# Non-local attention: the weighted sums move one pair later in five groups, and GpSimd's first addition of a block waits for DVE's last sum

**Profile.** The page is one execution under the profiler, slowest core; times in us unless marked ns, Lnnn a source line. Parts: engine busy times, 40 slices in busy tenths (PEclk is TensorE's granted clock), DMA queues, the critical chain, the costliest instruction groups (busy, mean ns, idle before and its releaser), DMA issues.

```text
span 704.2 us, 11218 instructions; the slowest of 8 cores (700.7 to 704.2 us)
## 1 busy us (share of the span) xinstructions
PE 636.4 (90%) x4224; PEld 345.2 (49%) x4224; DVE 502.4 (71%) x789; ACT 359.7 (51%) x656; POOL 480.3 (68%) x249
## 2 busy tenths in 40 slices
PE   3899697867699999999999999999999999999996
PEld 1235353536476554555455554555555555555432
DVE  3378878886888676676667676777777777777553
ACT  2141313027235756575665757565565665656663
POOL 4006555557845897979779797988778887788810
PEclk9999989898567999999999999999999999999999
DMA  8021100000000000000000000000000000000000
GB/s 200 3 70 37 35 2 1 2 1 1 0 1 1 0 9 1 9 0 8 1 8 1 8 9 1 8 1 9 0 8 8 1 8 0 9 8 1 7 8 8
DMA packets 4788, 8.80 MB, mean 12 GB/s; under 512 B 1024, under 2 KB 1408, under 8 KB 4736
## 3 DMA queue, kind: packets, MB, share of 16 engines
q1 hardware_dynamic: 3584, 6.97, 4.2%
q10 hardware_dynamic: 1152, 1.13, 0.7%
HBM read 5.99 MB, written 2.10 MB: 11 GB/s over the span
## 4 chain that ended last, share of the span: by engine, by line
PE 59%; ACT 10%; DVE 7%; issue 4%; POOL 3%; ACTq 0%; POOLq 0%; DVEq 0%
PE ps L819 21%; PE ps L873 17%; PE ps L784 13%; ACT prob L944 5%; POOL acc L486 3%; DVE tmax L992 3%; PE ps L831 2%; PE ps L63 2%; PE ps L840 1%; PE ps L72 1%; ACT ph L927 1%; DVE yn L1032 1%; ACT staged L104 1%; DVE av L378 1%; PE ps L793 1%
## 5 line engine op out<-in xcount | busy, mean ns | idle before, releaser
L992 DVE TENSOR_REDUCE tmax<-ps 128x1 f32<-128x512 f32 x512 | 323.7, 684 | 125.8 <-PE ps L784 122.5
L944 ACT ACTIVATE prob<-ps 128x512 f32<-128x512 f32 x512 | 270.4, 605 | 180.6 <-PE ps L873 178.2
L740 POOL TENSOR_TENSOR sums<-prob 128x1024 f32<-128x1024 f32 x75 | 179.6, 2395 | 62.9 <-ACT prob L944 62.4
L873 PE MATMUL ps<-th,ph 100*128 100x512 f32 x512 | 219.6, 434 | 2.8 <-ACT prob L944 2.8
L784 PE MATMUL ps<-ph,th 96*128 96x512 f32 x512 | 212.7, 420 | 8.6 <-DVE av L378 3.9
L743 POOL TENSOR_TENSOR sums<-sums,prob 128x1024 f32<-128x1024 f32 x75 | 178.0, 2373 | 23.6 <-ACT prob L944 15.6
L819 PE MATMUL ps<-prob,gt 128*32 128x512 f32 x1024 | 170.2, 598 | 2.1 <-DVE sum_last L1006 1.2
L873 PEld LDWEIGHTS ps<-th,ph 100*128 100x128 f32 x512 | 96.9, 191 | 109.2 <-issue 61.9
L822 PE MATMUL ps<-sums,ones 128*32 128x512 f32 x256 | 121.9, 598 | 0.0
L784 PEld LDWEIGHTS ps<-ph,th 96*128 96x128 f32 x512 | 101.5, 199 | 28.9 <-issue 7.9
L486 POOL TENSOR_TENSOR acc<-acc,av 128x512 f32<-128x512 f32 x56 | 71.2, 1271 | 12.7 <-DVE av L378 5.4
(11 more groups left out here) (75 smaller groups left out, 463.4 us busy)
## 6 DMA issues: line engine op xcount, KB each, us to landing
xw<-in_x SPq DMA_DIRECT2D x16, 297.0 KB, 4.9
out_dram<-osb SPq DMA_DIRECT2D x16, 128.0 KB, 2.2
headsum_sel<-in_headsum_sel ACTq DMA_DIRECT2D x1, 544.0 KB, 10.1
weights<-in_weights ACTq DMA_DIRECT2D x1, 256.0 KB, 3.5
w_proj<-in_w_proj ACTq DMA_DIRECT2D x1, 128.0 KB, 9.4
ident<-in_ident ACTq DMA_DIRECT2D x1, 64.0 KB, 10.7
bias_g<-in_bias_g ACTq DMA_DIRECT2D x1, 64.0 KB, 10.8
w_out<-in_w_out ACTq DMA_DIRECT2D x1, 32.5 KB, 10.3
```

The source lines that it names most:

```text
L740: nc.gpsimd.tensor_tensor(sums[:, d], a, b, ALU.add).then_inc(four_added, 1)
L873: nc.tensor.matmul(ps[:, n % SCORE_BANKS, :], ph[j][0:KR + ROWS, t * P:(t + 1) * P], th[j][0:KR + ROWS, cols], start=True, stop=True).then ...
L944: nc.scalar.activation(prob[:, prob_slot(g, t), :], ps[:, (MT * g + t) % SCORE_BANKS, :], ACT.Exp).then_inc(exp_done, 1)
L992: nc.vector.tensor_reduce(tmax[:, m % 2, k % 4, k // 4:k // 4 + 1], ps[:, ring_bank("slot", n), :], AX_X, ALU.max).then_inc(max_free, 1)
```

**Starting point.**

| what | value |
|---|---|
| time, median of 3 runs | 705.01 us |
| time of the profiled execution | 706.16 us |
| its span, slowest core (the 8 cores: 700.7 to 704.2) | 704.2 us |
| TensorE (PE) busy | 636.4 us, 90% |
| VectorE (DVE) busy | 502.4 us, 71% |
| GpSimd (POOL) busy | 480.3 us, 68% |
| ScalarE (ACT) busy | 359.7 us, 51% |
| chain that ended last, share on PE | 59% |
| PE / DVE / ACT / POOL busy in 534 to 565 us | 30.35 / 22.46 / 18.41 / 24.97 us |
| granted TensorE clock there | 1.00 |
| first additions of two blocks in a row on GpSimd start at | 407.17 and 439.07 us |
| PE's wait for `sum_last` | 1.2 us, once |

**Computes.**

```python
g_x = _proj(x, Wg, bg).transpose(0, 2, 1)        # 4096 x 32 an image
theta_x = _proj(x, Wt, bt).transpose(0, 2, 1)    # 4096 x 32
phi_x = _proj(x, Wp, bp)                         # 32 x 4096
f = jnp.einsum('bnd,bdm->bnm', theta_x, phi_x)   # 4096 x 4096
f_div_C = jax.nn.softmax(f, axis=-1)
y = jnp.einsum('bnm,bmd->bnd', f_div_C, g_x)
y = y.transpose(0, 2, 1).reshape(b, Wg.shape[0], h, w)
W_y = jnp.einsum('od,bdhw->bohw', Ww, y) + bw[None, :, None, None]
return W_y + x
```

**Change tried.** All but one of the entries of `STEPS_AFTER` move by one or two pairs, and steps 8, 9 and 10 become one group after t = 6 of the next block. The finish of a block and the projections get other places. GpSimd's wait for DVE's last sum moves from the fifth addition of a block to the first.

```diff
         STEPS = -(-MT // 3)
-        STEPS_AFTER = {11: (0, 1), 17: (2, 3), 23: (4, 5), 29: (6, 7), MT + 3: (8, 9), MT + 7: (10,)}
-        AFTER_LAST_SUM = 4
-        AFTER_COPY = 9
-        AFTER_OUT, AFTER_NORM, AFTER_BACK, AFTER_ADD = 11, 12, 14, 15
-        AFTER_G, AFTER_G_BIAS = 20, 21
-        AFTER_PROJ, AFTER_HI = 24, (25, 26, 27, 28)
+        STEPS_AFTER = {12: (0, 1), 19: (2, 3), 25: (4, 5), 31: (6, 7), MT + 6: (8, 9, 10)}
+        AFTER_LAST_SUM = 5
+        AFTER_COPY = 6
+        AFTER_OUT, AFTER_NORM, AFTER_BACK, AFTER_ADD = 12, 12, 19, 19
+        AFTER_G, AFTER_G_BIAS = 6, 6
+        AFTER_PROJ, AFTER_HI = 22, (22, 23, 24, 25)
         SLOTS = 4 * CHUNKS
         LEAD = 8
-        AFTER_NMAX, AFTER_ROW, AFTER_ROW_COPY = SLOTS - 1 - LEAD, 27, 27
+        AFTER_NMAX, AFTER_ROW, AFTER_ROW_COPY = SLOTS - 1 - LEAD, 30, 30
...
                 for d in range(SIXES):
                     a, b, c = six(g, d)
                     n = SIXES * g + d
+                    if g >= 1 and d == 0:
+                        pool.wait_ge(last_added, g)
                     if g >= 1 and d < SIXES - 1:
                         pool.wait_ge(pv_done, STEPS * (g - 1) + 2 * d + 4)
-                    elif g >= 1:
-                        pool.wait_ge(last_added, g)
                     pool.wait_ge(exp_done, MT * g + 2 + 6 * d + 4)
                     nc.gpsimd.tensor_tensor(sums[:, d], a, b, ALU.add).then_inc(four_added, 1)
                     pool.wait_ge(exp_done, MT * g + 2 + 6 * d + 6)
```

**Effect.** Faster: a run takes 3.7% less time than it did.

The kernel after takes 678.61 us (median of 4 runs, 678.44 to 678.64), where the kernel before took 705.01. The ratio is 0.9627, with a 95% interval of 0.9604 to 0.965: 3.7% faster, some 26 us. The ratio leaves out two disturbed runs of the kernel before, of 759.72 and 716.08 us.

A forecast was written before the change was run, and what follows sets the result against it. TensorE was taken to set the pace in the attention blocks (busy 30.35 of 31 us), so only its losses count. Gains and loss of 6 + 8 + 1 - 1 = 14 us, perhaps a little more, gave 690 us, likely 685 to 699.

The forecast's parts named there:

- One seam less per block: Between scores and weighted sums: joining step 10 to steps 8 and 9 saves 0.4 us, 15 times: 6 us.
- The transpose back: Two pairs behind the sum, it waits for DVE's normalization; moved to t = 19 the wait should vanish: 8 us.
- The tail: After the last scores, steps 6 and 7 cover part of step 10's 1.2 us wait for DVE's last sum: 1 us.
- DVE's last sum may hold up step 10: Behind one more maximum, the sum may delay step 10 by 0.1 to 0.2 us in some blocks: 1 us lost.
- GpSimd's late start: GpSimd's first addition waits for DVE's last sum, starting perhaps 1 to 2 us late; expected to be absorbed in the block.
- The ring of waits: GpSimd's late sums make TensorE, DVE and GpSimd wait for each other, over 1 us a block beyond savings: about 712 us.
- The small pieces now beside a group may give a little more: Small pieces of work placed beside a group of weighted sums might add a little gain; no size given.

**Why the prediction was right and where it failed.**

The forecast was 690 us, with 685 to 699 as the range; the kernel took 678.6, so the gain of 26 us is nearly twice the 14 forecast. The direction was right and the size was not, and one of the reasons was wrong.

**The main cause.** TensorE sets the pace of the attention blocks, and the change takes away the places where it waited for a short piece of another engine that stood too late in that engine's own list. In the order of size:

- DVE's normalization, 9.2 us. It stood behind the maximum of a pair that TensorE issues only after a whole group of weighted sums. With it moved alone, one place earlier, the kernel before took 696.5 us instead of 705.7.
- One weighted-sum step no longer a group of its own, about 6 us. Split off again in the kernel after, behind t = 8, it cost 6.3 us: in a block of the second image 0.32 us for entering and leaving the group and 0.28 for a wait on DVE's last sum, in a block of the first 0.27 in all. In the kernel before it was 0.45 us a block, a wait of 0.14 among it.
- ScalarE's copy of the sums, 4.8 us. With it moved alone, from after the exponential of t = 9 to that of t = 7, the kernel before took 700.9 us instead of 705.7.
- The places of ScalarE's four copies of the second image's projection and of the row of maxima, 3.9 us. Undone in the kernel after, it took 682.6 us, and only the blocks of the first image got longer.

These sum to 24 of the 26 us, though they were measured on two different kernels and need not add up. The distances between TensorE's starts account for the whole. A block of the second image got 1.48 us shorter: 0.67 at the transposes, 0.45 at the joined step and 0.34 at the projection. A block of the first image got another 0.74 shorter, at the row of maxima and the scores beside the projection of the second image. With 1.3 us in the last stretch that makes about 26 us. So the other moves, of the first groups and of g's projection, brought nothing that these distances show; none of them was run alone.

**One seam less per block (forecast 6 us): right in size.** The forecast read 0.4 us a block off one step's surroundings (0.35 and 0.1, so rather 0.45). They held two things: the step began 0.46 us after the last matmul, 0.14 more than the 0.32 of other groups, because DVE's last sum ended only at 407.40 us. In every block in which this sum held the step up, the step started 0.15 us after the sum's end, as here at 407.55. A bare seam is 0.32 us. Joining the step to the two before it took both away. That a wait was in the sum without being named as one, and left the sum right, is luck.

**The transpose back (forecast 8 us): the size nearly right, the reason wrong.** The forecast said that the transposes stood too near behind the sum for which the normalization is needed, and that a whole group of sums between them would hide it. But a whole group already lay between the projection and the transposes in the kernel before: the projection's matmuls started at 410.79 us, the group ran from 411.79, and the normalization came only at 415.03, as DVE first took the maximum of the pair behind the group. The normalization alone, moved one place up in DVE's list with the transposes left where they were, took away the wait in all 14 blocks and brought 9.2 us. The move of the transposes brought nothing. With them three pairs behind the projection again in the new kernel, no wait on the normalization came back; that kernel took 685.6 us, because the addition of x then freed a bank too late, and this wait accounts for the whole 0.60 us that a block lost. The forecast was near here only because the change moved the normalization as well.

**The tail (forecast 1 us).** The wait of 1.2 us for DVE's last sum is gone from the list: from the last pass ahead of step 10 to that step it was 1.84 us before and is 0.50 now. The stretch between the last two output projections got 1.3 us shorter. What the wait was worth was not tried by itself.

**DVE's last sum may hold up step 10 (forecast 1 us lost): did not happen, and closely so.** The sum ends at 508.58 us and step 10 starts at 508.74, 0.16 us later, where a step that was held up started 0.15 us later. In the blocks of the first image the sum ends 1.01 us ahead of the step. With the step split off after t = 6 it waited up to 1.1 us, 10.2 us in 14 waits, and that kernel took 693.8 us.

**GpSimd's late start is absorbed: right.** It now idles 2.75 us for the last sum in a block of the second image, 30.5 us in all, and no wait of TensorE on GpSimd is in the profile after. Before the change it idled 2.55 us in the same place, for exponentials, so its idle time there grew by only 0.2 us, and by 0.9 in a block of the first image. The ring of waits that was named as the way to a slower kernel did not form. That the wait costs nothing is read from the trace; the kernel without it was not run.

**The step that failed: the sum left out two terms.** "The small pieces now beside a group may give a little more" was all that the forecast had for the copy of the sums and for the placing of the second image's projection, and it put no number on them. They measured 4.8 and 3.9 us, 8.7 of the 12 us that were missing; about 1 us more came from the normalization (9.2 instead of 8), and 1 us was taken off for a hold-up of step 10 that did not come. The two terms could have been read from the trace before: the projection started 0.50 us after its last pair in every block but the last (410.29 to 410.79), where 0.23 is ordinary, with ScalarE's copy ending at 410.64; and six blocks of the first image had a row of maxima 0.62 us behind its pair. The forecast went by the list of waits. That list has 1.3 us for the copy, in 2 waits which both lie in the last block, and 1.4 us in 6 waits for the row of maxima, and it shows of each wait only the part in which the engine was recorded idle.

**What to carry to other kernels.**

Where one engine sets the pace, list the distances between the starts of its instructions over one period, and explain each that is above the ordinary one; here the list of waits showed 0.48 us where 0.64 were lost, and of the 0.27 us lost ahead of each output projection it showed nothing outside the last block. A wait on a short instruction of another engine asks first where that instruction stands in that engine's own list: one that could run during a long group should stand ahead of the work which that group holds back. Before a small step is put close behind its producer, put other steps of the same kind between them: here two such steps covered 1.2 us of wait and saved a seam as well.

**What the runs showed of the hardware.**

A change from the score matmuls to the narrow weighted-sum matmuls and back costs TensorE 0.32 us (0.09 in, 0.13 out, 0.10 at the first score; in groups of two and three steps 0.02 of the 0.13 lie behind the first pass), in groups of one, two and three steps alike, at a granted clock of 1.00 (2.4 GHz). For the group of one step, the 0.09 is taken from the others, since that step was held up in every block in which it stood alone behind a pair. Four transposes amid score matmuls cost no more than beside a group: 0.24 + 0.35 + 0.32 us of starts less two ordinary ones of 0.23, that is 0.45, in the kernel with the normalization moved alone, against 0.24 + 0.53 less the 0.32 of entering a group, that is 0.45, in the kernel after. The recorded duration of the output projection's eight matmuls fell from 1.08 to 1.00 us when their data were there in time.
